# A megakernel's first attention: the fourth rotated pair and three value tiles move in between the first scores

**Profiler page.** The page is one execution under the profiler, slowest core; times in us unless marked ns, Lnnn a source line. Parts: engine busy times, 40 slices in busy tenths (PEclk is TensorE's granted clock), DMA queues, the critical chain, the costliest instruction groups (busy, mean ns, idle before and its releaser), DMA issues.

```text
span 3621.8 us, 46051 instructions
## 1 busy us (share of the span) xinstructions
PE 3288.6 (91%) x17140; PEld 1665.7 (46%) x17184; DVE 2322.3 (64%) x3061; ACT 1654.4 (46%) x3015; POOL 1092.1 (30%) x828
## 2 busy tenths in 40 slices
PE   7979899999988989999789899997898898999999
PEld 3432336654423356544233566442244654544554
DVE  4558469956373699573644996646548975474564
ACT  1525457524354476243453763343627633342533
POOL 0079328710200188201000783010006840101010
PEclk9999999998989999989899999999999998998999
DMA  6030010031200010222000112220001113112020
GB/s 195 15 100 1 1 36 36 1 118 49 75 11 1 7 43 22 87 80 75 11 1 1 35 36 81 86 75 11 2 0 36 36 41 90 29 55 82 13 60 13
DMA packets 138676, 158.06 MB, mean 44 GB/s; under 512 B 49885, under 2 KB 99801, under 8 KB 138329
## 3 DMA queue, kind: packets, MB, share of 16 engines
q1 hardware_dynamic: 137977, 154.70, 13.5%
q10 hardware_dynamic: 480, 0.39, 0.0%
HBM read 101.43 MB, written 11.27 MB: 31 GB/s over the span
## 4 chain that ended last, share of the span: by engine, by line
PE 76%; DVE 8%; ACT 7%; issue 5%; DMA 2%; SPq 1%; ACTq 0%; DVEq 0%
PE banks L653 8%; PE banks L636 7%; PE banks L604 6%; PE banks L1365 6%; PE banks L1375 5%; PE banks L1142 4%; DVE row_max L709 3%; PE banks L1293 3%; PE banks L1280 3%; PE banks L824 3%; PE banks L983 3%; PE banks L1195 3%; PE banks L424 3%; ACT arena L772 2%; PE banks L1132 2%
## 5 line engine op out<-in xcount | busy, mean ns | idle before, releaser
L772 ACT ACTIVATE arena<-banks 128x512 f32<-128x512 f32 (+1 forms) x1216 | 652.0, 577 | 598.1 <-PE banks L639 378.5
L709 DVE TENSOR_REDUCE row_max<-banks 128x1 f32<-128x384 f32 (+4 forms) x960 | 739.9, 793 | 255.2 <-PE banks L607 170.4
L403 POOL TENSOR_SCALAR ln_rstd<-ln_mean_var 128x1 f32<-128x1 f32 x112 | 42.3, 378 | 1864.4 <-DVE ln_mean_var L359 1864.4
L604 PE MATMUL banks<-arena 96*128 96x128 bf16 (+2 forms) x1504 | 474.5, 365 | 87.9 <-DVE arena L1039 41.2
L1528 POOL TENSOR_TENSOR arena<-arena 128x1024 f32<-128x1024 f32 x204 | 477.9, 2366 | 132.8 <-PE banks L1375 93.0
L636 PE MATMUL banks<-arena 128*128 128x512 bf16 (+4 forms) x1524 | 450.8, 336 | 58.6 <-ACT arena L772 21.5
L1484 ACT ACTIVATE banks<-arena,A 128x511 f32<-128x511 f32 x512 | 330.5, 679 | 60.2 <-DVE arena L1583 50.4
L653 PE MATMUL banks<-arena 128*32 128x512 f32 (+3 forms) x3072 | 326.5, 498 | 0.9
L604 PEld LDWEIGHTS banks<-arena 96*128 96x128 bf16 (+1 forms) x1536 | 146.7, 103 | 385.6 <-DVE row_max L709 219.1
L434 ACT ACTIVATE xT<-banks 128x512 f32<-128x512 f32 x144 | 84.9, 597 | 477.4 <-PE banks L415 477.4
L1365 PE MATMUL banks<-arena 128*128 128x128 f32 x2048 | 258.3, 279 | 45.2 <-ACT arena L1466 45.2
(11 more groups left out here) (206 smaller groups left out, 5098.7 us busy)
## 6 DMA issues: line engine op xcount, KB each, us to landing
arena<-arena SPq DMA_DIRECT2D x312, 128.0 KB
arena<-state_rows SPq DMA_DIRECT2D x48, 512.0 KB, 3.8
arena<-in_W_inT SPq DMA_DIRECT2D x8, 2048.0 KB, 10.8
arena<-in_W_outT SPq DMA_DIRECT2D x4, 2048.0 KB, 10.9
arena<-in_x SPq DMA_DIRECT2D x4, 1024.0 KB, 5.9
arena<-in_wq SPq DMA_DIRECT2D x4, 1024.0 KB, 5.4
arena<-in_wk SPq DMA_DIRECT2D x4, 1024.0 KB, 9.2
arena<-in_wv SPq DMA_DIRECT2D x4, 1024.0 KB, 11.2
```

The source lines that it names most:

```text
L604: mm = pe.matmul(bank[:, at], a.q(GRP * hg + g)[0:a.rows[0]][:, qt * P:(qt + 1) * P], a.k(GRP * hg + g)[0:a.rows[0]][:, 0:tile.width], sta ...
L709: dve.tensor_reduce(m.mx[:, hg % 2, v:v + a.pair * tile.heads], scores, AX.X, ALU.max).then_inc(a.maxed, 1)
L772: act.activation(a.probs[:, i % SLOTS, tile.all()], m.bank[:, a.second_bank(i), tile.all()], ACT.Exp, scale=a.scale).then_inc(a.exped, 1)
```

**Old kernel.**

| what | value |
|---|---|
| median of three runs | 3616.01 us |
| profiled execution, its own time | 3623.53 us |
| its span | 3621.8 us |
| mean granted TensorE clock | 0.957 |
| TensorE busy | 3288.6 us (91%) |
| VectorE busy | 2322.3 us (64%) |
| ScalarE busy | 1654.4 us (46%) |
| chain that ended last, by engine | PE 76%, DVE 8%, ACT 7%, issue 5%, DMA 2% |

**Reference program.**

```
b, s, d = x.shape
q = (x @ wq).reshape(b, s, H, HD)
k = (x @ wk).reshape(b, s, H, HD)
v = (x @ wv).reshape(b, s, H, HD)
cos, sin = _rope_cos_sin(s, HD)
q = _apply_rotary(q, cos, sin)
k = _apply_rotary(k, cos, sin)
scale = 1.0 / jnp.sqrt(jnp.float32(HD))
scores = jnp.einsum('bqhd,bkhd->bhqk', q, k) * scale
causal = jnp.tril(jnp.ones((s, s), dtype=bool))
scores = jnp.where(causal[None, None], scores, jnp.finfo(scores.dtype).min)
probs = jax.nn.softmax(scores, axis=-1)
out = jnp.einsum('bhqk,bkhd->bqhd', probs, v).reshape(b, s, d)
return out @ wo
...
x = x + _L0_attn_a_ref(_layernorm(x, axis=-1), L0_attn_a_wq, L0_attn_a_wk, L0_attn_a_wv, L0_attn_a_wo)
```

**Change tried.** TensorE makes the three later value tiles one chunk of columns at a time, one behind each of the first twelve tiles of scores. VectorE rotates the fourth pair behind the maxima of tiles 0 and 2, takes the rest of its first split behind tile 6 and of its second behind tile 9. ScalarE copies the first of these value tiles between the two splits of the fourth pair. The scores wait only for the first three pairs to be read from their banks; the fourth pair's banks and the values are waited for ahead of the first turn of maxima.

```diff
@@ attend_tensor
     for u in range(lead):
         ahead(u)
+        behind(u)
@@ project_tensor
-    for t in range(1, NT):
-        values(t)
+def later_values_tensor(pe, m, a, u):
+
+    t, c = divmod(u, NC)
+    if t < NT - 1:
+        mm = values_tensor(pe, m, 1 + t, range(c, c + 1))
+        if c == NC - 1:
+            mm.then_inc(a.v_made, 1)
+
+def rotate(dve, m, a, n, z):
...
+    dve.tensor_tensor(m.ra, even, x[:, :], ALU.mult).then_inc(a.rope_a, 1)
+    dve.tensor_tensor(m.rb, odd, y[:, :], ALU.mult).then_inc(a.rope_b, 1)
+    dve.wait_ge(a.rope_a, 2 * n + z + 1)
+    dve.wait_ge(a.rope_b, 2 * n + z + 1)
+    dve.tensor_tensor(m.rqA[:, n % 2, z, :], m.ra, m.rb, op).then_inc(a.rotated, 1)
...
 def project_vector(dve, m, s, a):
     dve.wait_ge(s.latent_loaded, s.n_latent)
-    for n in range(4):
...
+    for n in range(3):
+        rotate(dve, m, a, n, 0)
+        rotate(dve, m, a, n, 1)
+        rest_of_rotated(dve, m, a, n)
+        last_of_rotated(dve, m, a, n)
+
+def last_rotation_vector(dve, m, a, u):
+
+    if u in (0, 2):
+        rotate(dve, m, a, 3, u // 2)
+    elif u == 6:
+        rest_of_rotated(dve, m, a, 3)
+    elif u == 9:
+        last_of_rotated(dve, m, a, 3)
@@ project_scalar
+        if n == 3:
+            values(1)
         for z in range(2):
             act.wait_ge(a.rest, 2 * n + z + 1)
             act.activation(m.partsA[:, n % 2, 1, z, :], m.rqA[:, n % 2, z, :], ACT.Copy).then_inc(a.split2, 1)
-    for t in range(1, NT):
-        values(t)
+    values(2)
+    values(3)
@@ stacks_a, values_a
-                    pe.wait_ge(attA.rope_b, 8)
+                    pe.wait_ge(attA.rope_b, 6)
...
+            def values_a(pe):
+                pe.wait_ge(attA.v_read, NT)
+                pe.wait_ge(attA.rope_b, 8)
```

More of the change, by code:

```diff
@@ L584, in slot_free, with attend_tensor @@
     return NT * hg + key_tiles(a)[x].block + 1
-def attend_tensor(pe, m, a, stacks_ready, values_ready):
+def attend_tensor(pe, m, a, stacks_ready, values_ready, behind=lambda u: None):
     firsts, seconds = max_tiles(a), key_tiles(a)
@@ L692, in attend_tensor, with attend_vector @@
     turn_output(NG - 1)
-def attend_vector(dve, m, a):
+def attend_vector(dve, m, a, behind=lambda u: None):
     firsts = max_tiles(a)
@@ L811, in project_tensor @@
 def project_tensor(pe, m, s, a):
-    def values(t):
-        values_tensor(pe, m, t, range(NC)).then_inc(a.v_made, 1)
     values_tensor(pe, m, 0, range(NC - 1, NC)).then_inc(a.v_made, 1)
@@ L826, in project_tensor @@
             mm.then_inc(a.projected, 1)
-    for t in range(1, NT):
-        values(t)
+def later_values_tensor(pe, m, a, u):
[5 more added lines that the diff above has]
+def rotate(dve, m, a, n, z):
+    even, odd = (m.bank[:, 2 * (n % 2) + i, :] for i in range(2))
+    x, y, op = ((m.cos, m.sin, ALU.subtract), (m.sin, m.cos, ALU.add))[z]
+    if z == 0:
+        dve.wait_ge(a.projected, 2 * n + 2)
+    if n + z:
+        dve.wait_ge(a.rotated, 2 * n + z)
+    dve.tensor_tensor(m.ra, even, x[:, :], ALU.mult).then_inc(a.rope_a, 1)
[3 more added lines that the diff above has]
+    dve.tensor_tensor(m.rqA[:, n % 2, z, :], m.ra, m.rb, op).then_inc(a.rotated, 1)
@@ new lines, in rest_of_rotated, with last_of_rotated @@
+def rest_of_rotated(dve, m, a, n):
+    for z in range(2):
+        rq = m.rqA[:, n % 2, z, :]
+        dve.wait_ge(a.split1, 2 * n + z + 1)
+        dve.tensor_tensor(rq, rq, m.partsA[:, n % 2, 0, z, :], ALU.subtract).then_inc(a.rest, 1)
+def last_of_rotated(dve, m, a, n):
+    for z in range(2):
+        dve.wait_ge(a.split2, 2 * n + z + 1)
+        if n >= 2:
+            dve.wait_ge(a.stack_loaded[n - 2], 12 * 16)
+        dve.tensor_tensor(m.partsA[:, n % 2, 2, z, :], m.rqA[:, n % 2, z, :], m.partsA[:, n % 2, 1, z, :],
+                          ALU.subtract).then_inc(a.stacked, 1)
@@ L2067, in first_pass_vector @@
                 project_vector(dve, m, s, attA)
-                attend_vector(dve, m, attA)
+                attend_vector(dve, m, attA, lambda u: last_rotation_vector(dve, m, attA, u))
                 if first:
@@ L2141, in first_pass_tensor @@
                 project_tensor(pe, m, s, attA)
-                attend_tensor(pe, m, attA, stacks_a, lambda pe: pe.wait_ge(attA.v_read, NT))
+                attend_tensor(pe, m, attA, stacks_a, values_a, lambda u: later_values_tensor(pe, m, attA, u))
                 output_tensor(pe, m, s, attA, m.wA[:, 3], lambda pe: None)
```

**Estimate beforehand.** Transfers of the stacked chunks, vector row maxima and the placing transfer were taken to bound attention A's lead-in; 2.3 us of later copy and about 2 of half clock, taken as 4 us a batch, 16 in all, gave 3632 us, range 3609 to 3650.

**After the run.** Change in run time: +0.20%.

The changed kernel takes 3622.68 us in the median of 13 runs, the kernel before 3614.94 us: ratio 1.0020, 95% interval 1.0013 to 1.0028. It is 7.7 us slower. A second measurement of the same two kernels gave 3621.6 against 3615.95 us, ratio 1.0018 (1.0009 to 1.0028). The forecast was 3632 us. Direction and range hold, but the forecast loss of 16 us is twice the measured one, and the outcome that was called the likeliest, slower by over 0.3% (chance 0.63), did not come: 0.20% lies within the 0.3% that had a chance of 0.22.

A forecast was written before the change was run, and what follows sets the result against it.

The forecast's parts named there:

- The scores start 4.3 us earlier, behind a hole: Lead-in of attention A: scores start at 817.0 instead of 821.3, after TensorE has nothing from 811.0 to 817.0.
- The vector engine needs 17.3 us from the first maximum to the copy: First maxima of attention A: 10.8 us before plus 6.5 for ten added vector operations; copy at 834.9 at the earliest.
- The hole halves the clock for the first two or three value chunks, which adds about 2 us: Start of the scores: TensorE at half clock after 6 us idle; chunks take 1.72 us each, adding about 2 us.
- The copy comes 4 us later: End of the first maxima, where they are copied for placing: the placing then starts 4 us later in each batch.
- the 4 us a batch stay to the end: Placing of the first maxima: x is issued later ahead of it; the loss is 4 us a batch, 16 in all.
- The row of 6.25 us for the placing: After the first maxima of attention A: the kernel before waits 6.25 us for the transfer that places them.
- The strongest way to the other side: Full clock up to the placing gains up to 3 us, placing 3 us shorter: about 3602 us; faster by over 0.3%: 0.15.

**Why the prediction was half right.**

The forecast was 3632 us, 16 us more than before, from 4 us in each of four batches; measured were 7.7 us.

The main cause of the measured loss is the half clock of TensorE after the hole that the moved values leave. After 4.6 to 6.7 us in which TensorE does nothing, the clock is at 0.50 for 3.4 to 6.0 us at the start of the scores, and in the second batch the first two value chunks take 1.81 us and not 0.91. With twenty matmuls in that hole whose result nothing reads, the same changed kernel takes 3614.05 us instead of about 3622, ratio to the kernel before 0.9996 (0.9986 to 1.0005): the whole loss of 0.2% is gone. Everything else that the change moves comes out nearly even. With the hole filled, the scores start 4.3 us earlier in each batch, the maxima up to the copy take 6.4 us longer, and the placing and the stretch behind it, up to the copy of the second group's maxima, are 2.8 us shorter.

Point by point, per batch:

- *The scores start 4.3 us earlier, behind a hole.* Right. The first score came 4.5 and 4.0 us earlier in two traces.
- *The vector engine needs 17.3 us from the first maximum to the copy.* Nearly right, as a floor. With the rotation and the splits alone moved, it was 16.6 us (17.31 from the first score), and the kernel was 17 us slower (ratio 1.0048). With the values moved as well and full clock, it was 17.0 us (17.69 from the first score).
- *The hole halves the clock for the first two or three value chunks, which adds about 2 us.* Right. From the first score to the copy it took 19.21 and 19.76 us in two traces, 1.5 to 2.1 more than with the hole filled. In the second batch of the first trace the clock was at 0.50 for five microseconds after the start. The Trainium skill, "TensorE: Matmul & The Clock Gate", section "HAM oscillation — how this bites in real kernels", has this pattern, a wait for data between groups of matmuls after which the next group starts cold; this case agrees, with a wait of 4.6 to 6.7 us and 0.50 behind it.
- *The copy comes 4 us later.* Right. It came 3.4 and 4.5 us later (33.71 + 19.21 and 34.19 + 19.76 against 49.49).
- *The load of x (1 MB, the input that is added back behind attention) is issued later, ahead of the transfers that place the maxima, and the 4 us a batch stay to the end.* This is the step that failed. The sum left the time from the copy to the first shifted score, which waits for the placing, unchanged, and with it what a later x does there. It fell from 7.36 to 4.99 and 5.06 us, 2.3 less, and the ramp behind it, from there to the copy of the second group's maxima, by another 0.3 to 0.5. So 4.0 predicted became 0.5 and 1.9 in the two traces, 2.1 and 7.5 us over four batches, where the timed difference is 7.7.

The row of 6.25 us for the placing was read as the price of two small transfers. It was the tail of x. In the second batch of the kernel before, x was asked for at 828.84 and took 10.8 us to land, at 839.6; the first shifted score started at 840.07. With the change, x was asked for 6.1 us later in its batch but took 7.5 us, to 843.4, and the first shifted score was at 843.78. Both follow the landing of x by 0.4 us, whatever the time of the copy, and in all eight batches of these two traces the two are at most 0.7 us apart. For the kernel before, then for the changed one, second batch: the issue of x, its size and us from issue to landing, and the first shifted score:

```profile
828.84 0.42 SPq L1883 DMA_DIRECT2D x_res<-in_x  x1
x_res<-in_x SPq DMA_DIRECT2D x1, 1024.0 KB, 10.8
840.07 0.61 PE banks L636
```

```profile
835.91 0.42 SPq L1914 DMA_DIRECT2D x_res<-in_x  x1
x_res<-in_x SPq DMA_DIRECT2D x1, 1024.0 KB, 7.5
843.78 0.61 PE banks L637
```

The load itself took 8.6 to 11.6 us before, 6.6 to 7.5 with the change and 5.0 to 5.1 when it was issued behind the placing, so it was shorter the less else was under way. When x was loaded behind the placing, the time from the copy to the first shifted score fell to 3.09 us in the kernel before, and its time by 0.35% (3601.65 us). The Trainium skill, "DMA: Bandwidth & Descriptors", section "Queues, rings and completion order", says that each transfer engine consumes what one issuer hands it in ring order. These runs agree: the rows of maxima took 6.25 us behind the megabyte of x and 1.88 us ahead of it.

The same slack explains a run that had been expected to lose: with the values alone moved, the copy came 3.8 us later and the kernel took 3616.8 us, ratio 1.0004 (0.9993 to 1.0014). The first shifted score still started 0.4 us behind the landing of x, in all four batches.

The strongest way to the other side (3602 us) was a clock that stays up as far as the placing, worth up to 3 us, and a placing that is 3 us shorter. It was nearly right in its placing (2.3 us shorter) and wrong in its clock. The clock was at 0.50 at the start of the scores, it fell again in the wait for the placing (0.73 over those 6 us) and was 0.70 in the 6 us behind it, so the ramp gained 0.3 to 0.5 us, not 3.

What stays open is how much of the timed result the shorter placing pays. Three timed comparisons bear it out, if the traced copies are typical. The copy comes 3.4 to 4.5 us later in each batch with the change, which unpaid would be 14 to 18 us, and the timed interval ends at 10.1. With the values alone moved it would be 15 us, and the interval ends at 5.1; with the rotation and the splits alone moved 24 us, and the interval ends at 23.1. Against it stand the two kernels that load x behind the placing: the placing there has nothing to pay back, and still the changed kernel is 7.4 us slower and not the 14.6 us that the traces show. The interval of that difference just reaches 14.6 us, and one of its two traces is of the shortest of eight executions.

**What to carry to other kernels.**

Work that seems to stand in the way of a critical chain may be filling a hole that a transfer makes: before moving it, look up when the next thing can really start, and what TensorE does until then: here, behind 4.6 to 6.7 us of nothing, the scores had 3.4 to 6.0 us of half clock. A wait put down to a small transfer is to be compared with the landing of the large transfer issued just ahead of it; if the two coincide, a later producer costs little up to that landing (here 3.8 us later a batch, ratio 1.0004), and the gain lies in the order of the issues (here 13.5 us, the largest gain of all the runs).

**What the runs showed of the hardware.**

- Twenty matmuls of the identity in a hole of 4.8 to 6.4 us, with 0.3 to 1.9 us still idle behind them, kept the granted clock at 1.00 up to the copy in all four batches. Without them it was 0.50 when the scores began in seven of eight batches of two traces, and in the eighth it fell to 0.50 within 0.4 us.
- The two small transfers of the maxima took 6.25 us behind the load of x, issued 4.2 us ahead of them, and 1.88 us ahead of it.
- The 1 MB load of x took 8.6 to 11.6 us issued right behind the last stack of the kernel before, 6.6 to 7.5 us with the change, and 5.0 to 5.1 us issued behind the placing.
- The stack of the second pair, issued by the same instructions each time, let the scores start between 32.3 and 36.2 us after the first projection in the four batches of one trace, so one trace of this lead-in is uncertain by several microseconds in the sum; two traces of the same kernel gave 258.1 and 263.6 us.
